# Self-attention steps of a decoder layer: two buffers for the normalized row's high and low parts, and a new order around the layer-norm transposes

### What does this kernel compute?

```python
x = x + attn(_layernorm(x), Wqkv, Wout)         # rope on q and k, mask (j <= i) & (j > i - 64), softmax
x = x + xattn(_layernorm(x), ctx, w_q, w_k, w_v, w_o)
x = x + ffn(_layernorm(x), W_fc, ln_w, ln_b, W_proj)   # gelu, layernorm, absmean weights
```

### What does the change do?

A second pair of buffers `xh2`, `xl2` is allocated, and groups alternate between the two pairs. On TensorE the layer-norm transposes move from behind both value products to between them; the scores of group i precede the second half of the probability transposes of group i - 1; for groups 1 and 2 the two value products swap their banks, and each waits for one roped pair fewer or the same; the four loop steps are written out. ScalarE makes `xh` before it copies the second value product and splits its piece of the cross weights last. VectorE makes the normalized row (`x_norm`) early in steps 2 to 5, ahead of the residual, and before the last rope in steps 0 and 1 (and for the cross row in step 6, as the last of the self steps). GpSimd rotates the fourth pair before it scales the fourth probability tile.

```diff
--- before.py
+++ after.py
@@ -57,10 +57,11 @@
 class Norm:
 
 
-    def __init__(self, small, xn, xh, xl):
+    def __init__(self, small, xn, xh, xl, xh2=None, xl2=None):
         self.xn = xn
         self.xh = xh
         self.xl = xl
+        self.halves = [(xh, xl), (xh2, xl2)]
         self.stats = small.stats
         self.mv = small.mv
         self.vareps = small.vareps
@@ -278,6 +279,8 @@
         woraw = sb("woraw", [P, I1 // P, D], at=r_2 + 12288)
         w2 = sb("w2", [P, 2, WP, F], F32R, at=r_2)
         cs_q = sb("cs_q", [P, 2, P])
+        nxt[0] += (-nxt[0]) % 256
+        norm_x.halves[1] = (sb("xh2", [P, DC, GT], F32R), sb("xl2", [P, DC, GT], F32R))
         assert nxt[0] <= nc.sbuf_usable_end, nxt[0]
 
 
@@ -321,6 +324,9 @@
                 return ((0, 1, 0, 1), (1, 0, 1, 0), (1, 0, 1, 0))[n][c]
             return (1, 1, 0, 1)[c]
 
+        def v_bank(n, b):
+            return 1 - b if isinstance(n, int) and n in (1, 2) else b
+
         late = [ps_x, ps_t[0]]
         z_bank = [ps_t[1], ps_x]
 
@@ -445,7 +451,8 @@
                 last.then_inc(ph.out_ready, 1)
 
 
-            def a_qk(n, c):
+            def a_qk(n, c, slot):
+                xh, xl = norm_x.halves[slot]
 
                 pe.wait_ge(A.xl_ready, n + 1)
                 for ab in range(2):
@@ -455,10 +462,11 @@
                                        w1l[:, d, col:col + P], xh[:, d, :], xl[:, d, :], d == 0, d == DC - 1)
                 last.then_inc(A.pj_ready, 1)
 
-            def a_v(n, b):
-                pe.wait_ge(A.roped, 4 * n + (4 if isinstance(n, int) and 0 < n < 3 else 3 + b))
+            def a_v(n, b, slot):
+                xh, xl = norm_x.halves[slot]
+                pe.wait_ge(A.roped, 4 * n + 3 + b)
                 for d in range(DC):
-                    last = product(ps_p[b][:, :], xh[:, d, b * T:(b + 1) * T], xl[:, d, b * T:(b + 1) * T],
+                    last = product(ps_p[v_bank(n, b)][:, :], xh[:, d, b * T:(b + 1) * T], xl[:, d, b * T:(b + 1) * T],
                                    w1h[:, d, 2 * I1:], w1l[:, d, 2 * I1:], d == 0, d == DC - 1)
                 last.then_inc(A.pj_ready, 1)
 
@@ -466,7 +474,7 @@
 
                 pe.wait_ge(A.rotated, 4 * i + 4)
                 wait_if(pe, A.masked, i * T1)
-                pe.wait_ge(A.v_ready, NB * i + 1)
+                pe.wait_ge(A.v_ready, NB * i + 1 + v_bank(i, 0))
                 for b in range(NB):
                     for q in range(2):
                         cols = slice((2 * b + q) * P, (2 * b + q + 1) * P)
@@ -595,10 +603,10 @@
                 else:
                     pe.wait_ge(w1k_ready, 1)
                     pe.wait_ge(A.roped, c - 1)
-                a_qk(0, c)
+                a_qk(0, c, 0)
             pe.wait_ge(w1l_ready, 3)
-            a_v(0, 0)
-            a_v(0, 1)
+            a_v(0, 0, 0)
+            a_v(0, 1, 0)
             ln_transposes(A, 1)
 
 
@@ -608,23 +616,24 @@
                 par = {"first": 0, "second": 1}.get(slot, slot)
                 if not first:
                     av_waits(A, i - 1, 0)
-                    tr_waits(A, i - 1, 1)
                     av(A, i - 1, 0, vA[:, 1 - par, :, :])
-                    tr(A, i - 1, 1)
                 pe.wait_ge(A.xl_ready, n + 1)
                 a_s(i)
+                if not first:
+                    tr_waits(A, i - 1, 1)
+                    tr(A, i - 1, 1)
                 pe.wait_ge(A.v_ready, NB * i + 2)
-                a_qk(n, 0)
+                a_qk(n, 0, 1 - par)
                 pe.wait_ge(A.masked, T1 * i + 1)
                 if first or second:
-                    a_qk(n, 1)
+                    a_qk(n, 1, 1 - par)
                     pe.wait_ge(A.roped, 4 * n + 1)
                 else:
                     a_out(i - 2, ps_p[0])
                     pe.wait_ge(A.roped, 4 * n + 1)
-                    a_qk(n, 1)
+                    a_qk(n, 1, 1 - par)
                     pe.wait_ge(A.resid_done, i - 1)
-                a_qk(n, 2)
+                a_qk(n, 2, 1 - par)
                 if not first:
                     av_waits(A, i - 1, 1)
                     tr_waits(A, i, 0)
@@ -633,30 +642,29 @@
                     tr_waits(A, i, 0)
                 tr(A, i, 0)
                 pe.wait_ge(A.roped, 4 * n + 2)
-                a_qk(n, 3)
-                a_v(n, 0)
-                a_v(n, 1)
+                a_qk(n, 3, 1 - par)
+                a_v(n, 0, 1 - par)
                 pe.wait_ge(A.masked, T1 * i + T1)
                 if m is None:
                     ln_transposes(X, 0)
                 else:
                     ln_transposes(A, m)
+                a_v(n, 1, 1 - par)
             a_step(0, "first", 2)
             a_step(1, "second", 3)
             pe.wait_ge(wo_ready, 1)
-            with pe.Fori(0, 2) as k:
-                a_step(2 * k + 2, 0, 2 * k + 4)
-                a_step(2 * k + 3, 1, 2 * k + 5)
+            for i in range(2, G - 2):
+                a_step(i, i % 2, i + 2)
             a_step(G - 2, 0, None)
 
 
             i = G - 1
             av_waits(A, i - 1, 0)
-            tr_waits(A, i - 1, 1)
             av(A, i - 1, 0, vA[:, 0, :, :])
-            tr(A, i - 1, 1)
             pe.wait_ge(X.xl_ready, 1)
             a_s(i)
+            tr_waits(A, i - 1, 1)
+            tr(A, i - 1, 1)
             pe.wait_ge(A.v_ready, NB * G)
             a_out(i - 2, ps_p[1])
             pe.wait_ge(w2_ready, 4)
@@ -860,6 +868,12 @@
             def copy(out, in_):
                 return nc.scalar.activation(out, in_, ACT.Copy)
 
+            def a_hi(n, slot):
+                act.wait_ge(A.lnt_done, n + 1)
+                if not (isinstance(n, int) and n < 2):
+                    act.wait_ge(A.pj_ready, (n - 1) * A.U)
+                copy(norm_x.halves[slot][0][:, :, :], ps_x[:, :].rearrange("p (c n) -> p c n", c=DC)).then_inc(A.xh_ready, 1)
+
             def x_hi(ph, n):
                 act.wait_ge(ph.lnt_done, n + 1)
                 wait_if(act, ph.pj_ready, n * ph.U)
@@ -892,7 +906,7 @@
                 act.wait_ge(A.pj_ready, n * A.U + 4 + b + 1)
                 if not (isinstance(n, int) and n < 2):
                     act.wait_ge(A.av_done, (n - 1) * A.W)
-                copy(vA[:, par, b, :], ps_p[b][:, :]).then_inc(A.v_ready, 1)
+                copy(vA[:, par, b, :], ps_p[v_bank(n, b)][:, :]).then_inc(A.v_ready, 1)
 
             def table_for(func):
 
@@ -909,14 +923,14 @@
 
             w1_split_hi(0)
             w1_split_hi(1)
-            x_hi(A, 0)
+            a_hi(0, 0)
             w1_split_hi(2)
             w1_split_hi(3)
             act.wait_ge(ld_wo, 16)
             copy(woh[:, :, :], woraw[:, :, :]).then_inc(woh_done, 1)
             a_v(0, 0, 0)
             a_v(0, 1, 0)
-            x_hi(A, 1)
+            a_hi(1, 1)
 
             def ctx_hi(n):
                 act.wait_ge(ld_ctx, 16 * (n + 1))
@@ -941,14 +955,14 @@
                 if start:
                     act.wait_ge(w1l_ready, 3)
                     act.wait_ge(w1k_ready, 1)
-                w2_split_hi(i)
-                a_v(n, 1, 1 - par)
                 if m is None:
                     ctx_hi(0)
-                    act.wait_ge(A.pj_ready, A.U * G)
+                    act.wait_ge(A.pj_ready, A.U * (G - 1))
                     x_hi(X, 0)
                 else:
-                    x_hi(A, m)
+                    a_hi(m, par)
+                a_v(n, 1, 1 - par)
+                w2_split_hi(i)
             a_step(0, 0, 2)
             act.wait_ge(wo_ready, 1)
             a_step(1, 1, 3)
@@ -1178,6 +1192,12 @@
                                                    ph.norm.rstd[:, b:b + 1], ALU.subtract, ALU.mult)
                 last.then_inc(ph.xn_ready, 1)
 
+            def a_lo(n, slot):
+                dve.wait_ge(A.xh_ready, n + 1)
+                xh, xl = norm_x.halves[slot]
+                tt(xl[:, :, :], ps_x[:, :].rearrange("p (c n) -> p c n", c=DC), f32(xh[:, :, :]),
+                   ALU.subtract).then_inc(A.xl_ready, 1)
+
             def x_lo(ph, n):
                 dve.wait_ge(ph.xh_ready, n + 1)
                 tt(ph.norm.xl[:, :, :], ps_x[:, :].rearrange("p (c n) -> p c n", c=DC), f32(ph.norm.xh[:, :, :]),
@@ -1237,7 +1257,7 @@
 
             w1_split_lo(0)
             w1_split_lo(1)
-            x_lo(A, 0)
+            a_lo(0, 0)
             dve.wait_ge(ld_c, 16)
             nc.vector.tensor_scalar(cs_q[:, :, :], const[:, 0:2, :], SCALE, None, ALU.mult).then_inc(masks_ready, 1)
             a_rope(0, 0)
@@ -1252,10 +1272,10 @@
             dve.wait_ge(ld_m, 16)
             masks_out(0, mask_w)
             masks_out(1, mask_c)
-            x_lo(A, 1)
+            a_lo(1, 1)
             dve.wait_ge(masks_ready, 3)
 
-            def a_step(i, m):
+            def a_step(i, par, m):
                 n = i + 1
                 start = isinstance(i, int) and i == 0
                 early = isinstance(i, int) and i < 2
@@ -1270,6 +1290,8 @@
                     x_stats(A, m)
```

(23 more changed lines are left out.)

### What did one profiled run look like?

The page is one execution under the profiler, slowest core; times in us unless marked ns, Lnnn a source line. Parts: engine busy times, 40 slices in busy tenths (PEclk is TensorE's granted clock), DMA queues, the critical chain, the costliest instruction groups (busy, mean ns, idle before and its releaser), DMA issues.

```text
span 529.1 us, 14891 instructions
## 1 busy us (share of the span) xinstructions
PE 507.9 (96%) x5238; PEld 456.0 (86%) x5238; DVE 342.7 (65%) x1496; ACT 362.0 (68%) x1146; POOL 251.4 (48%) x248
## 2 busy tenths in 40 slices
PE   8778899999999999999999999999999999999897
PEld 8667789888989889888999899889989989988797
DVE  4686687788773546379766566656546655565686
ACT  4166676667577788787696677688679668668832
POOL 3675675686674243142382345136137235423650
PEclk9899999999999999999999999999999999999999
DMA  8401101101110050000000000000002000000001
GB/s 285 158 2 42 42 2 43 40 2 38 41 61 3 1 180 2 1 22 1 2 21 2 1 17 8 2 0 20 0 0 79 0 20 1 1 20 1 1 2 59
DMA packets 11168, 16.16 MB, mean 31 GB/s; under 512 B 752, under 2 KB 9200, under 8 KB 11120
## 3 DMA queue, kind: packets, MB, share of 16 engines
q1 hardware_dynamic: 11120, 15.54, 8.7%
HBM read 13.44 MB, written 2.10 MB: 29 GB/s over the span
## 4 chain that ended last, share of the span: by engine, by line
PE 81%; DVE 9%; ACT 3%; issue 3%; POOL 3%; DMA 1%; SPq 0%; DVEq 0%; POOLq 0%
PE ps_p L400 14%; PE ps_p L402 12%; PE ps_p L401 12%; PE ps_o L424 8%; PE ps_t L435 5%; PE ps_s L534 5%; PE ps_x L400 3%; PE ps_x L401 3%; PE ps_x L402 3%; PE ps_p L553 2%; PE ps_p L476 2%; PE ps_p L554 2%; PE ps_p L565 2%; PE ps_x L577 2%; PE ps_x L576 2%
## 5 line engine op out<-in xcount | busy, mean ns | idle before, releaser
L873 ACT ACTIVATE prob<-prob,mx 128x128 f32<-128x128 f32 x384 | 148.8, 391 | 32.5 <-DVE mx L1193 32.5
L1576 POOL TENSOR_TENSOR prob<-prob,rc 128x512 f32<-128x512 f32 x96 | 99.8, 1046 | 121.1 <-DVE rc L1200 114.4
L873 ACT ACTIVATION_READ_ACCUMULATOR prob<-prob,mx 128x1 f32 x384 | 72.9, 190 | 0.0
L1193 DVE CUSTOM_DVE_ANT_0 prob<-ps_s,mask_c 128x128 f32<-128x128 f32 x256 | 56.9, 287 | 6.3 <-issue 6.2
L861 ACT ACTIVATE probT<-ps_t 128x512 f32<-128x512 f32 x96 | 51.7, 592 | 13.0 <-PE ps_t L435 12.6
L1200 DVE RECIPROCAL rc<-sm 128x4 f32<-128x4 f32 x96 | 16.5, 174 | 60.0 <-ACT prob L873 60.0
L1583 POOL TENSOR_TENSOR ropec<-ropec,ropes 128x256 f32<-128x256 f32 x64 | 47.3, 761 | 2.8 <-DVE ropes L1221 2.8
L1204 DVE TENSOR_TENSOR ol<-ps_o,oh 128x512 fp32r<-128x512 f32 x48 | 33.0, 687 | 19.3 <-ACT oh L861 19.3
L1645 POOL TENSOR_TENSOR grstd<-gvareps,neghalf 128x1 f32<-128x1 f32 x16 | 8.8, 551 | 69.4 <-DVE gvareps L1383 69.4
L400 PE MATMUL ps_p<-xh,w1h 128*128 128x256 f32 x128 | 37.5, 293 | 1.9 <-DVE ropes L1221 1.7
L861 ACT ACTIVATE vB<-ps_p 128x512 f32<-128x512 f32 x32 | 19.0, 593 | 29.8 <-PE ps_p L402 29.8
(11 more groups left out here) (195 smaller groups left out, 1688.1 us busy)
## 6 DMA issues: line engine op xcount, KB each, us to landing
stage<-wx SPq DMA_DIRECT2D x8, 512.0 KB, 3.4
craw<-ctxT SPq DMA_DIRECT2D x8, 256.0 KB, 2.9
out<-x_sb SPq DMA_DIRECT2D x7, 256.0 KB, 2.1
x_sb<-x SPq DMA_DIRECT2D x1, 1536.0 KB, 10.2
w1raw<-wqkv SPq DMA_DIRECT2D x2, 512.0 KB, 6.1
fraw<-wfcT SPq DMA_DIRECT2D x1, 1024.0 KB, 5.0
fraw<-wprojT SPq DMA_DIRECT2D x1, 1024.0 KB, 8.2
x_sb<-x SPq DMA_DIRECT2D x2, 256.0 KB, 4.3
```

The source lines that it names most:

```text
L873: last = nc.scalar.activation(p, p, ACT.Exp, bias=mx[:, t % 4, h:h + 1], scale=-1.0, accum_out=sm[:, t % 4, h:h + 1])
L1193: last = nc.vector.tensor_tensor_reduce(prob[:, t % 4, h * P:(h + 1) * P], bank[:, h * P:(h + 1) * P], masks[:, h, :], -1.0, 3.0e38, ALU.a ...
L1576: tt(p, p, bcast(rc[:, t % 4, :], P), ALU.mult).then_inc(ph.normed, 1)
```

### What were the times without the change?

| | |
|---|---|
| time, median of 3 runs | 529.87 us (529.8 to 529.92) |
| the profiled execution's own time, and its span | 530.89 us, 529.1 us |
| PE busy (TensorE matmul) | 507.9 us, 96% of the span |
| DVE busy (VectorE) | 342.7 us, 65% |
| ACT busy (ScalarE) | 362.0 us, 68% |
| POOL busy (GpSimd) | 251.4 us, 48% |
| mean granted clock of TensorE | 0.994 |
| chain that ended last, by engine | PE 81%, DVE 9%, ACT 3%, issue 3%, POOL 3%, DMA 1% |

### What did the forecast say?

TensorE was taken to bound the self steps, with the chain leaving it once per steady step for rope and normalization on VectorE. Terms: 2.5 + 1.7 - 0.5 = 3.7 us less, 526.2 us, range 523.6 to 528.8.

### Faster or slower?

The edit saved 1.1% of the run time.

The kernel after takes 523.85 us (median of 4 runs, 523.41 to 524.13), the kernel before 529.84 us beside it; the ratio is 0.9885, 95% interval 0.9867 to 0.9904. That is 6.0 us less, where 3.7 us was predicted. The profiled spans are 522.0 and 529.1 us, 7.1 us apart; the profiled execution of the kernel before was itself 1 us above its median.

The account below looks back on a forecast made before the run.

Parts of the forecast that it names:

- The path through VectorE bounds the steady step: Steady steps: the chain leaves TensorE once, for the fourth pair's rope (0.68 us) and the normalization (1.92 us) on VectorE.
- a wait of 0.3 to 0.4 us in each of six steps: TensorE's waits for xn before the layer-norm transposes, said to show half of the shortfall.
- Removing both waits gives 0.5 us a step, 2.5 us in five steps: Steady steps: TensorE's waits for xn and of the second value product for the rope both go, 2.5 us in all.
- The first steps give 1.7 us: First two steps: swapped banks shorten the first rope wait; earlier high and low parts and fewer pauses help; 1.7 us estimated.
- Earlier high and low parts: First two steps: they bring the next scores forward; part of the 1.7 us, no size of its own.
- fewer pauses bring the clock back: Matmuls near 38.60 us take 0.43 us; fewer pauses may restore full clock sooner; no size of its own.
- Late exponentials and the late residual cost 0.5 us: ScalarE's probability copy (1.09 us) precedes the exponentials, normalization precedes the residual; about 0.1 us a step, 0.5 us lost.
- The way to a slower kernel: Late exponentials and late residual each stall TensorE 0.5 us or more in all steps, giving 531.5 us; chance of slower 0.07.

### Why the forecast had the direction right and the size too small

The outcome is 6.0 us less (529.84 to 523.85 us). The main cause is that TensorE no longer waits for VectorE at two places: at the end of the self steps, for the normalized row, and in steps 0 and 1, for a rope. The two edits that do only this, put into the kernel before (the row made early in steps 2 to 5, the banks of the value products swapped for groups 1 and 2), gave 524.18 us, ratio 0.9896 (0.9875 to 0.9917), where the whole change gave 0.9885 (0.9867 to 0.9904). Alone the early row gave 527.97 us. The two kernels reach nearly the same time in different places: against the kernel before, steps 2 to 6 gained 4.5 us in the whole change and 2.4 us with the two edits; the first two steps, set against the same steps at full clock, gained 1.4 us in the whole change and 2.4 us with the two edits.

- *The path through VectorE bounds the steady step.* Right. The forecast read from the chain of waits that between the last pair's projection and the layer-norm transposes the step runs over the rope and the normalization (1.92 us). In the kernel after, the chain of the steady steps has no piece of VectorE there. It misread one detail, a wait of 0.3 to 0.4 us in each of six steps: there were five at the ends of steps 2 to 6, 0.27 to 0.41 us, and the sixth, 0.21 us, lay in the first 12 us.

- *Removing both waits gives 0.5 us a step, 2.5 us in five steps.* This term was too small, 2.5 us where 4.5 us were measured, and it is the step that failed. A steady step fell from 18.29 to 17.32 us, and steps 2 to 6 together from 91.66 to 87.15 us, 4.5 us. The forecast took the cost of the waits from the idle time in the records and from an estimate of the value products' length. But the wait ahead of the transposes was longer than the 0.33 us that the records show as idle: the second value product needs 1.51 us to its follower when nothing waits and took 1.99 us, 0.48 us more; the modelled ends of matmuls reach into the idle time. Behind the wait TensorE also started slower: the four transposes held it for 0.64 or 0.65 us from start to start when they had waited and 0.53 us in the same place without a wait. In step 6, behind the longest wait, 0.41 us, it was only 0.56 us; why is open. Together this is 0.60 us a step, which is what the steady steps lost with the early row alone (18.29 to 17.69 us). The transposes between the value products gave the rest: 0.23 us because they fill the time in which the second value product waited for the rope, and about 0.1 us because they hold TensorE for only 0.36 us there, less 0.06 us that the second value product is longer. The Trainium skill, TensorE: Matmul & The Clock Gate, section on what each phase of a matmul is for, says that the drain of one matmul overlaps the fill of the next, so that only a stream of them goes at full rate; the 0.65 us behind a wait against 0.53 us without one agree with that in direction, and the 0.56 us of step 6 shows that the price is not fixed.

- *The first steps give 1.7 us.* About right, for a partly wrong reason. From the first scores to the third the kernel after took 33.99 us; the kernel with the early row alone, whose first steps are those of the kernel before and ran at full clock, took 36.03 us. Of these 2.04 us, 0.65 us are transposes moved behind the scores, so the true gain is 1.4 us. More was there to be had: in the kernel with only the early row in steps 2 to 5 and the swap, so with the old place of the row in these two steps, they took 33.62 us with those transposes included, 2.4 us less. In the change the row stands ahead of the last rope in steps 0 and 1, and the second value product then waits for this rope: the transposes held TensorE for 1.10 and 1.11 us there instead of 0.36, with idle times of 0.47 and 0.48 us for the rope. The forecast had two other reasons. Earlier high and low parts had nothing to bring forward: in the kernel before, the scores wait for the low part only ahead of step 0 (1.47 us), and that wait stayed (1.46 us). That fewer pauses bring the clock back was not shown: the kernel with the early row alone runs the same instructions up to there as the kernel before, and its granted clock from 36 to 42 us was 1.00 where the other had 0.72. The lower clock is a matter of the execution: up to the second scores the profiled execution of the kernel before took 43.33 us and the other 42.45 us. By this it accounts for about 1 us of the 7.1 us between the two spans, not of the 6.0 us between the medians.

- *Late exponentials and the late residual cost 0.5 us.* Not in the steady steps, which show no wait of TensorE for them. The residual started 1.6 us behind the start of the row and still in time for its bank. In the last group TensorE waits 0.17 us for a copy that ScalarE makes behind the late exponentials; the stretch from the last scores to the end is 0.52 us longer, less than the 0.65 us of transposes that moved into it. So this term was about nothing where the forecast had 0.5 us, and 4.5 us, 1.4 us and 0.1 us make the 6.0 us.

- *The way to a slower kernel.* It did not come, but the margin is thin in another place than was feared. What the rest of the change adds to the two simple edits is at most about 1 us and not shown by the medians, and its parts hold each other up. In the kernel after, one pair of buffers instead of two gave 527.69 us; the layer-norm transposes moved back behind both value products gave 530.67 us, as slow as before; the probability transposes moved back ahead of the scores, with GpSimd's new order kept, gave 534.07 us, slower than before; with GpSimd's order put back as well, 525.19 us, whose ratio 0.9895 is not clear of the 0.9885 of the whole change. The scores need the low part of the next group's row, which takes 1.5 us behind the layer-norm transposes. Before, 1.02 us of value products and 0.64 us of probability transposes covered it. With the scores first the second of these is gone, and only a value product behind the transposes (1.57 us) replaces it, which in turn needs a second pair, because the next group's high part is then written while the second value product still reads the parts of the group before.

What stays open: the two simple edits and the whole change differ by 0.3 us in the median, inside the spread of 4 runs each. That the remaining parts gain about 1 us rests on the steps in the profiled executions (2.1 us less in steps 2 to 6, 0.4 us more in steps 0 and 1, 0.7 us more behind them), not on the medians, and it is not shown: of the runs with a mean granted clock of 0.999 or 1.000 the two edits took 523.38 and 523.54 us and the whole change 523.41 us, of those with 0.997 they took 524.82 and 524.95 us against 523.66 to 524.13 us. It is open, too, why the swap lowered the median by 3.8 us where the two first steps show 2.4 us. The whole change with the row behind the last rope in steps 0 and 1 was not tried.

### What carries over to other kernels?

Where a busy engine waits for another at the same place in each step, first ask whether the other could have done that work earlier in its own order: moving two instructions up on VectorE gave 2 us here without a buffer. A wait on TensorE can cost more than the idle time in its row (0.60 us here where the row showed 0.33 us), so size it from start to start of the neighbours against the same group without a wait. And judge a reordering of several engines as one: undoing a half of it lost 10 us and said little about the worth of the whole.

### What was not expected of the hardware?

The pair of instructions that makes the normalized row took 1.94 to 2.00 us at the end of steps 2 to 6 of the kernel before, 1.43 us in its early place, and 0.73 us where GpSimd ran nothing beside it. Timelines of VectorE and GpSimd, the kernel before, then the kernel after:

```profile
130.56 1.99 DVE L1177 TENSOR_SCALAR xn<-x_sb,x_mv,x_rstd 128x256 f32 x2
...
129.92 1.43 POOL L1583 TENSOR_TENSOR ropec<-ropec,ropes 128x256 f32<-128x256 f32 x2
131.30 1.10 POOL L1576 TENSOR_TENSOR prob<-prob,rc 128x512 f32<-128x512 f32 x1
...
168.08 0.73 DVE L1177 TENSOR_SCALAR xn<-x_sb,x_mv,x_rstd 128x256 f32<-128x256 f32 x2
```

```profile
115.97 1.43 DVE L1191 TENSOR_SCALAR xn<-x_sb,x_mv,x_rstd 128x256 f32 x2
...
116.13 1.12 POOL L1599 TENSOR_TENSOR prob<-prob,rc 128x512 f32<-128x512 f32 x1 [2.02 <-DVE rc L1220]
```

In the kernel before GpSimd was in the middle of a rotation when the row began, and its scaling followed, so both instructions of the row ran beside GpSimd. In the early place only a scaling that started 0.16 us behind the row ran beside it. In both places the row in these lines ends 0.15 us behind GpSimd's scaling. The shortest single one of these instructions takes 0.40 us in the trace of the kernel before, the longest 1.13 us. The Trainium skill, SBUF — State Buffer, section on the two sides of SBUF, describes a port pair that VectorE, in some of its instructions, shares with GpSimd, each holding it for a whole instruction with the other blocked; the longer times beside GpSimd's work fit that, but no run here isolates it. So the row was shorter in its early place as well as out of TensorE's way; what the shorter instruction alone is worth was not measured.
